# Heavy attention of a routed transformer block on TensorE: queries of two batches in one run, output projection in two column tiles, weights through a bf16 one-hot

### Which function is being tuned?

```python
# H = 8 heads, DH = 64, NQ = 64 queries and NKV = 128 keys of 256 tokens
light = local_attn(_ln(x, ln_w, ln_b), Wqkv, Wout_l)
sq, iq = route(x, rt_q, NQ)        # scores and indices: a fixed number of iterations, then top_k
skv, ikv = route(x, rt_kv, NKV)
xq, xkv = x[br, iq], x[br, ikv]
# heavy_attn: _rms, q = xq Wq, k and v = xkv Wkv, v times skv, one null key and value ahead,
# softmax over 129 keys in each head, heads joined, Wout_h
heavy = heavy_attn(xq, xkv, skv, gamma, Wq, Wkv, Wout_h, null_kv) * sq[..., None]
out = jnp.broadcast_to(null_q[None, None, :], (b, n, d))
out = out.at[br, iq].set(heavy)
return out + light                 # the caller: x = x + 0.5 * this
```

### Which lines change?

- The key weights are gathered by a one-hot in bf16, which GpSimd makes (`mark`), and the weights are split into three bf16 parts (`part_weights`) whose products VectorE sums (`sum_weights`).
- The queries of two batches are projected in one run of matmuls (`project_q`), so batches are gathered two ahead.
- The output projection accumulates two column tiles, one for each half of the heads, behind each other's `tile_position`; the sum of the halves is left to `put_back`, whose one-hot now has 128 rows.
- The null query is added to the unchosen tokens by GpSimd (`lift`), no longer as a 65th row of the matmul.
- The order of steps on TensorE, ScalarE and VectorE is another one.

```diff
             def gather(b, parity):
 
                 pe.wait_ge(S["hot"], b + 1)
                 for h in range(HALVES):
-                    ins = pe.matmul(bank[1][:, 0:NKV + NQ], y_all[:, (b - first) * HALVES + h, :], h_hot[parity][:, h, :],
-                                    start=h == 0, stop=h == 1)
+                    ins = pe.matmul(gathered_bank(S, b)[:, 0:NKV + NQ], y_all[:, (b - first) * HALVES + h, :],
+                                    h_hot[parity][:, h, :], start=h == 0, stop=h == 1)
                 ins.then_inc(S["x_psum"], 1)
-                for h in range(HALVES):
-                    ins = pe.matmul(bank[3][:, 0:1], h_hot[parity][:, h, 0:NKV], h_w[:, h, b - first:b - first + 1],
-                                    start=h == 0, stop=h == 1)
+
+            def gather_weights(b, parity, at=0):
+
+                pe.wait_ge(S["hmark"], b + 1)
+                if b == S["first"]:
+                    pe.wait_ge(S["horder"], S["nth"] * (2 * B + 5) + 5)
+                wait(pe, S["hout"], b - 3)
+                for h in range(HALVES):
+                    ins = pe.matmul(bank[3][:, at:at + 3], h_mark[parity][:, h, :], h_parts[:, h, b - first, 0:3],
+                                    start=h == 0, stop=h == 1, skip_group_check=True)
                 ins.then_inc(S["w_psum"], 1)
...
             def project_q(b):
-                pe.wait_ge(S["w"], b + 1)
+
+                pe.wait_ge(S["xT"], b + 2)
+                pe.wait_ge(S["w"], b + 2)
                 for t in range(PAIRS):
                     at = W_AT["h_q"][0] + t * P
-                    ins = pe.matmul(bank[3][:, t * NQ:(t + 1) * NQ], w_sb[:, at:at + P], h_xT[:, NKV:NKV + NQ],
-                                    start=True, stop=True)
+                    ins = pe.matmul(bank[3][:, t * 2 * NQ:(t + 1) * 2 * NQ].rearrange("p (n q) -> p n q", n=2),
+                                    w_sb[:, at:at + P], h_xT[:, :, NKV:NKV + NQ], start=True, stop=True)
                 ins.then_inc(S["q_psum"], 1)
...
             def heavy_project_out(b):
+
                 pe.wait_ge(S["hoT"], b + 1)
+                pe.wait_ge(S["w"], min(b + 4, end))
+                if (b - first) % 2 == 0 and b + 2 < end:
+                    pe.wait_ge(S["kq"], keys_and_queries(b + 2))
                 for j in range(2):
                     for cc in range(2):
                         at = W_AT["h_o"][0] + (2 * j + cc) * D
-                        ins = pe.matmul(bank[7][0:NQ, 0:D], h_oT[:, j, cc * NQ:(cc + 1) * NQ], w_sb[:, at:at + D],
-                                        start=j + cc == 0, stop=j + cc == 2)
+                        rows = slice(cc * NQ, (cc + 1) * NQ)
+                        ins = pe.matmul(bank[3][rows, 0:D], h_oT[:, j, rows], w_sb[:, at:at + D],
+                                        start=j == 0, stop=j == 1, skip_group_check=True, tile_position=(0, cc * NQ))
                 ins.then_inc(S["hout_psum"], 1)
...
-            pe.wait_ge(S["cols"], S["nth"] + 1)
+            pe.wait_ge(S["cols"], 2 * S["nth"] + 1)
             gather(first, 0)
-            project_k(first)
+            gather(first + 1, 1)
+            project_k(first, 0)
+            gather_weights(first, 0)
+            gather_weights(first + 1, 1, 3)
             project_q(first)
             pe.wait_ge(S["light"], S["last"])
             pe.wait_ge(S["zero"], FILLS * (S["nth"] + 1))
             pe.wait_ge(S["slots"], 3 * S["nth"] + 3)
-            project_v(first)
+            project_v(first, 0)
...
-                heavy_scores(b)
+                ahead2, behind2 = b + 2 < end, b - 2 >= S["first"]
+                heavy_scores(b, parity)
                 if early:
                     latent_turn(n)
                 if not first:
                     heavy_turn_out(b - 1)
+                if behind2:
+                    put_back(b - 2, parity, b - 2)
+                if ahead2:
+                    gather(b + 2, parity)
+                    gather_weights(b + 2, parity)
+                heavy_turn(b, 0)
+                if not first:
+                    spread_slots(b - 1)
                 if not last:
-                    gather(b + 1, 1 - parity)
-                spread_slots(b)
-                if not first:
-                    heavy_project_out(b - 1)
-                heavy_turn(b, 0)
-                if not last:
-                    project_k(b + 1)
-                heavy_turn(b, 1)
+                    project_k(b + 1, 1 - parity)
                 if early:
                     latent_qk(n)
+                if not last and parity:
+                    project_q(b + 1)
+                if last:
+                    heavy_project_out(b - 1)
+                    spread_slots(b)
                 if not last:
-                    project_q(b + 1)
-                if not first:
-                    put_back(b - 1, 1 - parity)
+                    project_v(b + 1, 1 - parity)
+                heavy_turn(b, 1)
                 heavy_values(b)
-                if not last:
-                    project_v(b + 1)
+                if last:
+                    put_back(b - 1, 1 - parity, b)
+                elif not first:
+                    heavy_project_out(b - 1)
                 if early:
                     latent_v(n)
...
-            copy_x(S["first"])
+            copy_x(S["first"], 0)
+            copy_x(S["first"] + 1, 1)
             copy_k(S["first"])
-            copy_v(S["first"])
+            copy_v(S["first"], 0)
...
-                if not last:
-                    copy_x(b + 1)
+                if b + 2 < S["last"]:
+                    copy_x(b + 2, parity)
                 heavy_exponentials(b, 1)
...
+            def mark(b, parity):
+
+                if b - S["first"] >= 2:
+                    pool.wait_ge(S["w_psum"], b - 1)
+                pool.wait_ge(S["hot"], b + 1)
+                at = b - S["first"]
+                pool.tensor_tensor(h_mark[parity][:], h_hot[parity][:, :, 0:NKV],
+                                   h_in3[:, at * HALVES:(at + 1) * HALVES].unsqueeze(2).to_broadcast([P, HALVES, NKV]),
+                                   ALU.mult).then_inc(S["hmark"], 1)
+
+            def lift(b):
+
+                at = b - S["first"]
+                xs = x[:, at * HALVES:(at + 1) * HALVES, :]
+                wait(pool, S["lifted"], 2 * b)
+                pool.tensor_tensor(h_lift[:], w("null_q").unsqueeze(1).to_broadcast([P, HALVES, D]),
+                                   h_unpicked[:, :, at:at + 1].to_broadcast([P, HALVES, D]), ALU.mult)\
+                    .then_inc(S["lifted"], 1)
+                pool.wait_ge(S["lifted"], 2 * b + 1)
+                pool.tensor_tensor(xs, xs, h_lift[:], ALU.add).then_inc(S["lifted"], 1)
...
-                pool.wait_ge(S["light"], S["last"])
+            pool.wait_ge(S["light"], S["last"])
+            pool.wait_ge(S["cols"], 2 * S["nth"] + 2)
+            mark(first + 2, 0)
 
             def null_values(b, parity, first, last):
 
+                if b + 3 < S["last"]:
+                    mark(b + 3, 1 - parity)
...
@@ -2423,6 +2497,9 @@
                 pool.tensor_tensor(h_null[:], w("null_v").rearrange("p (t d) -> p t d", t=PAIRS),
                                    h_p[:, :, NKV:NKV + 1].to_broadcast([P, PAIRS, DH]), ALU.mult)\
                     .then_inc(S["hnull"], 1)
+                if b - S["first"] < B // 2:
+                    lift(2 * b - S["first"])
+                    lift(2 * b - S["first"] + 1)
...
+            def part_weights():
+
+                order = S["nth"] * (2 * B + 5)
+                w_cols = r_cols[:, 1, :, B:2 * B]
+                dve.tensor_copy(h_parts[:, :, :, 0], w_cols).then_inc(S["horder"], 1)
+                dve.wait_ge(S["horder"], order + 1)
+                dve.tensor_tensor(h_rest[0][:], w_cols, h_parts[:, :, :, 0], ALU.subtract).then_inc(S["horder"], 1)
+                dve.wait_ge(S["horder"], order + 2)
+                dve.tensor_copy(h_parts[:, :, :, 1], h_rest[0][:]).then_inc(S["horder"], 1)
...
+                dve.tensor_copy(h_parts[:, :, :, 2], h_rest[1][:]).then_inc(S["horder"], 1)
+                dve.tensor_scalar(h_unpicked[:], r_cols[:, 0, :, 0:B], float(NQ), 0.5, ALU.is_equal, ALU.mult)\
+                   .then_inc(S["cols"], 1)
...
+            def sum_weights(b, n=1):
+
+                dve.wait_ge(S["w_psum"], b + n)
+                wait(dve, S["hv"], b - 1)
+                at = (b - first) % 2
+                dve.tensor_reduce(h_ws[:, at:at + n], bank[3][:, 0:3 * n].rearrange("p (n k) -> p n k", k=3),
+                                  AX_X, ALU.add).then_inc(S["w"], n)
 
             def copy_heavy_q(b):
-                dve.wait_ge(S["q_psum"], b + 1)
-                dve.tensor_scalar(h_q[:], bank[3][:, 0:256].rearrange("p (t q) -> p t q", t=PAIRS),
+
+                dve.wait_ge(S["q_psum"], S["nth"] * (B // 2) + (b - first) // 2 + 1)
```

(125 more changed lines are left out.)

38 lines of the change are left out of this document (16 added, 22 removed).

### What does the profiler show before the change?

One profiled execution on the slowest core, in us unless ns is written; L12 is line 12 of the kernel. 1 busy time (PEld: TensorE's weight loads), 2 busy tenths in 40 slices (PEclk: granted clock), 3 DMA queues, 4 the chain that ended last, 5 costly groups with the idle time before them and its releaser, 6 DMA issues.

```text
span 833.3 us, 22028 instructions
## 1 busy us (share of the span) xinstructions
PE 763.1 (92%) x8674; PEld 533.2 (64%) x8674; DVE 574.4 (69%) x1616; ACT 404.9 (49%) x1004; POOL 184.6 (22%) x376
## 2 busy tenths in 40 slices
PE   2869999996869999999999899999999999998997
PEld 2745555553746777776787455555466777777885
DVE  4637878775654777777666777888765777785664
ACT  3524554542514544443455267777744444443443
POOL 6003454332010100000337245651200010000000
PEclk9969999997969999999999789999999999999999
DMA  6000000000000000000004303333000000000000
GB/s 236 1 0 1 1 2 1 1 1 1 1 1 2 2 2 3 2 3 2 2 8 123 100 17 85 103 95 91 2 2 2 3 2 2 3 2 3 15 13 26
DMA packets 13763, 20.05 MB, mean 24 GB/s; under 512 B 1504, under 2 KB 12128, under 8 KB 12256
## 3 DMA queue, kind: packets, MB, share of 16 engines
q1 hardware_dynamic: 13520, 18.48, 7.5%
q10 hardware_dynamic: 144, 0.20, 0.1%
HBM read 14.35 MB, written 4.19 MB: 22 GB/s over the span
## 4 chain that ended last, share of the span: by engine, by line
PE 83%; DVE 9%; ACT 4%; issue 3%; DMA 1%; DVEq 0%; SPq 0%; ACTq 0%
PE bank L1814 8%; PE bank L1894 7%; PE bank L1880 5%; PE bank L1857 4%; PE bank L1139 4%; PE bank L1182 4%; PE bank L1920 3%; PE bank L1821 3%; PE bank L1167 3%; PE bank L614 3%; PE bank L2100 2%; PE bank L2052 2%; PE bank L626 2%; PE bank L2039 2%; PE bank L2047 2%
## 5 line engine op out<-in xcount | busy, mean ns | idle before, releaser
L2475 DVE TENSOR_REDUCE arena<-bank 128x4 f32<-128x768 f32 x64 | 61.4, 959 | 59.0 <-PE bank L1857 51.1
L1551 DVE TENSOR_REDUCE arena<-bank 128x2 f32<-128x512 f32 x128 | 86.0, 688 | 21.7 <-PE bank L1139 19.9
L1323 ACT ACTIVATE arena<-bank 128x512 f32<-128x512 f32 x128 | 75.5, 598 | 35.2 <-PE bank L1167 34.6
L1814 PE MATMUL bank<-arena,w_sb 128*128 128x256 f32 x256 | 74.7, 417 | 0.7 <-ACT arena L2180 0.7
L2392 POOL TENSOR_TENSOR arena<-arena,c_sb 128x8 bf16<-128x8 f32 x32 | 8.8, 276 | 271.4 <-issue 231.1
L2223 ACT ACTIVATE arena<-bank 128x768 f32<-128x768 f32 x64 | 51.9, 811 | 25.4 <-PE bank L1886 25.4
L1814 PEld LDWEIGHTS bank<-arena,w_sb 128*128 128x128 f32 x256 | 45.3, 196 | 19.9 <-issue 14.6
L1139 PE MATMUL bank<-arena 72*128 72x256 bf16 x256 | 52.2, 289 | 3.1 <-DVE arena L1551 3.0
L1880 PE MATMUL bank<-arena 64*64 64x192 f32 (+1 forms) x1024 | 54.9, 309 | 0.0
L1880 PEld LDWEIGHTS bank<-arena 64*64 64x64 f32 x1024 | 35.1, 132 | 25.5 <-issue 22.2
L1167 PE MATMUL bank<-arena 128*128 128x256 bf16 x256 | 49.5, 276 | 0.3 <-ACT arena L1323 0.2
(11 more groups left out here) (316 smaller groups left out, 1759.0 us busy)
## 6 DMA issues: line engine op xcount, KB each, us to landing
arena<-q_dram SPq DMA_DIRECT2D x24, 192.0 KB
arena<-k_dram SPq DMA_DIRECT2D x24, 192.0 KB
w_sb<-w_dram SPq DMA_DIRECT2D x2, 1538.5 KB, 10.1
q_dram<-arena SPq DMA_DIRECT2D x24, 64.0 KB, 2.8
k_dram<-arena SPq DMA_DIRECT2D x24, 64.0 KB, 2.1
x<-x_dram SPq DMA_DIRECT2D x4, 256.0 KB, 4.5
out_dram<-x SPq DMA_DIRECT2D x4, 256.0 KB, 2.3
arena<-arena SPq DMA_DIRECT2D x32, 4.0 KB
```

The lines of the kernel that those rows point to most:

```text
L1323: act.activation(a_pT[:, u % (2 * GROUP), :, :].rearrange("p k t -> p (k t)"), bank[2 + u % 2][:, :], ACT.Exp).then_inc(S["p"], 1)
L1551: dve.tensor_reduce(a_mx[:, i % 2, :, u % GROUP], bank[s % 2][:, :].rearrange("p (h k) -> p h k", h=HALVES), AX_X, ALU.max, negate=True).t ...
L1814: ins = pe.matmul(to[:, j * T:(j + 1) * T], w_sb[:, at:at + P], S["light_memory"].zT[b % 2][:], start=True, stop=True)
L2475: dve.tensor_reduce(S["light_memory"].mx[:, s, :, :, i].rearrange("p h j -> p j h"), two_banks(0)[:, :, 0:SPAN].rearrange("p j (h k) -> p ...
```

### What were the times without the change?

| | |
|---|---|
| time, median of 3 runs | 833.65 us (833.39 to 836.31) |
| the profiled execution: its own time, its span | 835.5 us, 833.3 us |
| TensorE busy (matmul), share of the span | 763.1 us, 92% |
| VectorE, ScalarE, GpSimd busy | 574.4, 404.9, 184.6 us |
| granted TensorE clock, mean share of full speed | 0.967 |
| chain that ended last: TensorE, VectorE, ScalarE | 83%, 9%, 4% |
| one batch of heavy attention, second run, in that chain (scores at 782.45 us to scores at 790.15 us) | 7.69 us |
| first heavy scores of the second run, end of the span | 768.57 us, 833.3 us |

### What happened to the run time?

Run time went up by 0.77%.

The changed kernel takes 840.49 us (median of 8 runs, 837.63 to 843.12) against 834.06 us for the kernel before (8 runs, 830.07 to 836.59): the ratio is 1.0077, 95% interval 1.0046 to 1.0108. It is slower, by 0.8%.

The account below looks back on a forecast made before the run. TensorE was taken to bound heavy attention, at 7.69 us a batch. Net savings of 6 to 7 us in all, less about 1.5 us twice for longer starts, gave 4 us off: 829.5 us, between 825.5 and 834.0.

Parts of the forecast that it names:

- the weights: Gather of the key weights on TensorE: 0.34 us a batch falls to an estimated 0.17 with a bf16 one-hot in one pass.
- The queries of two batches: Query projection on TensorE: 0.84 us for one batch becomes 0.89 for two, so 0.45 a batch.
- TensorE's sum: Heavy attention: three shrunk steps take 1.1 us of TensorE off a batch; net 0.4 to 0.5 us is kept.
- ScalarE's copy of the turned probabilities: Heavy attention, ahead of the values: TensorE waits for ScalarE to copy the second turn out, idling 0.47 us.
- the turn: Turn of the probabilities on TensorE in heavy attention: standing alone, it costs another 0.15 us.
- a longer start of each heavy stage: Both first batches gathered, a third pick ahead of the first queries' copy: about 1.5 us, twice.
- the two column tiles of the output: Output projection on TensorE: 1.02 us a batch falls to 0.5 as two column tiles side by side.
- the new GpSimd work I expect to fit: A marking and two liftings a batch on GpSimd, 626 ns for an operation of this width, expected to fit.
- The gain of a batch: Heavy attention, two runs of eight batches: net 0.4 to 0.5 us a batch, 6 to 7 us in all.
- The other way out that it named: Null values wait on GpSimd behind the marking; heads' output 0.6 us late in 14 batches, about 838 us; slower: 0.12.

### Why was the prediction wrong?

The prediction was 829.5 us, 4 us faster; the kernel took 840.5 us, 0.77% slower.

**What was right: TensorE's sum.** The prediction took 1.1 us of work off TensorE a batch, gave 0.47 us back for ScalarE's copy of the turned probabilities and 0.15 for the turn, and another 1.5 us for a longer start of each heavy stage; these terms give 3 to 4 us off, so that its 4 us is the upper end. In the second run of the block, where no steps of a next stage stand between, it came out so: a batch takes 7.28 us instead of 7.69, the wait for the copy is 0.47 us in each of the eight batches, the scores start 5.82 us behind the first gather instead of 4.17 (1.65 more), and the stage is 2.1 us shorter, against some 2 expected. The queries of two batches took 0.89 us, the two column tiles of the output 0.54 to 0.59 us (0.5 expected), the weights 0.21 (0.17 expected). That the stage agrees so well is in part luck: the liftings slow a product of VectorE there, which the prediction had at nothing, and with GpSimd's new work in another order the same stage was 3.05 us shorter than before.

**The step that failed: "the new GpSimd work I expect to fit".** For this the prediction gave only how long one operation takes (626 ns), and 184.6 us busy in a span of 833.3 looks like room. The work does fit: with all of it kept and only its order changed, TensorE reached the scores of the last batch of the first run 65.03 us behind the first gather, against 64.64 in the kernel before and 73.11 in the changed one. What was wrong is the wait: GpSimd goes through its program in order, and the new work was put ahead of what others wait for. In the first run of the block GpSimd also prepares the next stage (roots of the token variances, splits of its queries and keys). In the costliest places of the changed kernel, GpSimd's lifting of two batches takes 3.1 us ahead of the end of a root, VectorE waits 2.9 us for that root, and TensorE stands idle for 3.15 us. Two batches later GpSimd's marking waits for VectorE's pick, with GpSimd idle for 5.39 us, and holds back the root's start by 2.65 us, and a split and the null values behind it; TensorE stands idle for 3.63 us.

GpSimd's load alone does not explain this. Where the first of the two idles came, the kernel before has GpSimd busy for 3.24 of 17 us (414 to 431 us). Only where the second came is it nearly full, with 15.88 of 18.10 us (window and its length; busy us and count of TensorE, of its weight loads, of VectorE, ScalarE and GpSimd; granted clock, DMA share, GB/s):

```profile
433.30:451.40 18.10, 17.28 (x154) 14.47 (x154) 12.49 (x38) 8.87 (x33) 15.88 (x27) 1.00 0.35 91
```

**The main cause of the measured time** is thus GpSimd's order in the first run: that stage is 9.35 us longer than before, and 8.47 us of this are lost up to the scores of its last batch. With the marking put behind the null values and the liftings behind the root, all work kept, 8.1 of these 8.47 us were gone and the kernel took 834.2 us, the same as the kernel before (ratio 1.0012, 0.9987 to 1.0038). The marking moved alone took 5.3 of them off (836.3 us for the kernel), the liftings moved alone 2.8 (838.0 us). Of the 9.35 us, 6.0 are the two idles (6.78 us, less 0.79 of the same wait before), and about 4.3, an estimate, the slow granted clock behind them, 0.70 and 0.58 in the 6 us after each. The two together are more than the loss; the other waits of the new order, the clock at the stage's end and the work saved make up the difference.

**It took two things.** The liftings alone, added to the kernel before at the same place, cost nothing (ratio 1.0005, 0.9994 to 1.0016). There the put back of a batch, and with it the token statistics and the root, came half a batch earlier, and the root's end had slack (1.4 us in the kernel before, from 421.30 to 422.66 us). The change moved the put back later on TensorE, which uses up the slack, and then put work ahead of the root. The prediction names neither the later put back nor what waits for it. With the marking out of the way and the liftings still ahead of the root, the first idle was 2.23 us, so it is not the marking alone; the marking was not tried in the kernel before.

**What was summed too widely.** The gain of a batch was counted for both runs. With GpSimd's new work put in the other order, the second run's last scores come 3.0 us earlier behind their first gather than before (53.55 against 56.52 us), the first run's 0.4 us later. There the waits for GpSimd take what TensorE saves: with the null values also put ahead of a split of the next stage, the wait only went to another batch (3.26 us at the last one, 836.2 us). That GpSimd's splits set the pace of these batches is argued from this and not shown, and whether the remaining 2 us of the first run could be won in another way wasn't tried.

**The other way out that it named** was near: null values held back behind the marking, slower at about 838 us. VectorE did wait 11.1 us in the first run for the null values, but in the second run not at all. The prediction spread its price (0.6 us in each of 14 batches) evenly, where TensorE's two long waits stood in two batches of the first run, and had neither the root nor the clock in it.

### What carries over to other kernels?

Before work goes to an engine that seems free, list what stands behind the new instructions in its program and who waits for that, and what the new work itself waits for: an engine can be idle and still hold others up. Then read its load in the window where the work will run, not over the span. When a step is moved later on the bounding engine, follow its results to the other engines: their slack is what the move spends. An idle of the matmul engine can be charged twice, once as idle and once as the slow clock behind it, as here behind 3.15 and 3.63 us; behind the 1.71 and 2.09 us that were left with GpSimd's new work in the other order the granted clock stayed at 1.00.

### What did the runs show of the hardware?

VectorE's last product of a batch, with both inputs in the core's memory (L2862, 128x256), took 0.43 us alone and, in the second run, up to 0.89 us beside a lifting of GpSimd. In the timelines of the changed kernel, first VectorE:

```profile
799.47 0.43 DVE L2859 TENSOR_TENSOR arena<-bank,arena 128x256 f32<-128x256 f32 x1 [1.58 <-PE bank L2112]
799.93 0.89 DVE L2862 TENSOR_TENSOR arena<-arena 128x256 f32<-128x256 f32 x1
```

and GpSimd at the same time:

```profile
799.81 0.73 POOL L2473 TENSOR_TENSOR x<-x,arena 128x256 f32<-128x256 f32 x1
```

The lifting ends at 800.54 us and the product at 800.82, as if the product had waited for most of it. The Trainium skill, "SBUF — State Buffer", section "Who interferes with whom", states that a VectorE instruction with two inputs in this memory contends with a GpSimd instruction that reads it, that the ports which the two share are an exclusive lock, and that the order of issue decides which of them blocks; this trace agrees, within what these spans can tell.

This line's 16 products took 8.3 us after and 7.3 us before, and 7.3 us with the liftings left out. In the second run four of them took 0.64, 0.84, 0.89 and 0.68 us, 1.3 us more than alone, and TensorE waits for the product. With the marking put behind the null values and the liftings behind the root the same four took 0.43, 0.45, 0.65 and 0.45 us, with the liftings left out 0.43 each, and the stage was 0.95 and 0.85 us shorter than in the change.

The next stage's normalisation (L318, two operations) shows a larger price, beside GpSimd's splits and not its new work. It took 0.60 us without a split beside it, 1.00 us in the kernel before ahead of its wait of 0.79 us, and 1.32 us in the changed kernel ahead of the idle of 3.63 us, with a split that starts at 449.29 us beside it:

```profile
442.48 1.00 DVE L318 TENSOR_SCALAR arena<-x,mean_var,roots 128x128 f32<-128x128 f32 x2
...
449.44 1.32 DVE L318 TENSOR_SCALAR arena<-x,mean_var,roots 128x128 f32<-128x128 f32 x2
```
